# Running maxima of attention scores: one VectorE instruction over two PSUM banks in place of one per bank

## The chip, the cores and the metric

The kernel runs on one core of a Trainium2 chip. The metric is the device time of one execution in microseconds (us). Engines are named as the profile names them: PE is TensorE's matrix multiplication and PEld its loading of weights, DVE is VectorE, ACT is ScalarE, POOL is GpSimd, SP is the engine that issues most DMAs. PSUM has eight banks of 128 partitions x 512 fp32 values.

## The reference

The input x has 4096 tokens of 256 features. All of it is one program:

```python
xn = layernorm(x)
s  = attention_block(xn)            # 16 heads of 16 features, causal, rotary q and k; then a 256-1024-256 network
g  = silu(mixture_of_experts(xn))   # 8 experts, top 2 with a capacity, and a shared network for the overflow
out = x + s * g

# inside attention_block, for each head
scores = where(key > query, -inf, q @ k.T / sqrt(16))
attn   = softmax(scores) @ v
```

Softmax needs for every query and head the maximum of its scores over the keys up to its own position. The change is in how those maxima are made.

## The kernel before, in words

The program has three stages: `project_tokens` (layer norm, q, k, v, the shared network), `attend` (attention, with the routing of the experts beside it) and `networks` (output projection and the networks). The change is in `attend` and its planner.

**Steps.** `attend` goes through 32 steps: 4 groups of 4 heads (`HG = 4`), and in each group the 8 blocks of 512 queries, in the order of `ORDER` (L711). Step (group, c) has the queries of block c and the keys of blocks 0 to c.

**Two passes.** Scores are computed twice. The *maximum pass* puts queries on the partitions. A job (j, heads, kc) multiplies 128 queries (j = 0 to 3) with the 512 keys of block kc into one PSUM bank (L1134), and DVE reduces the bank to one maximum per query (L1316). When all jobs of a step are reduced, `finish` (L1319 to L1331) folds them into one number per query and head and cuts it into two bf16 parts. PE turns these to rows (L1168), ACT copies them (L1265) and a DMA writes them beside the queries, so that the second pass has the maximum already subtracted. The *score pass* puts 128 keys on the partitions: a tile (key block, head) is one matmul into one of three banks (L1183), ACT takes its exponential into PB (L1289), and PE multiplies four heads' tiles with V, each head in 32 of the array's columns, into the bank PV (L1204). That last product I call the weighing. It can be done for all 512 queries of a key block at once, or in two halves.

**Diagonals.** Where kc = c, later keys must be hidden. Job j then has 128(j+1) keys, and two small matmuls (L1145; in the score pass L1188) add -1e30 above the diagonal. `diagonal_jobs` (L700) makes for j = 0, 1 jobs of two heads (t, t+2) side by side in one bank, for j = 2, 3 jobs of one head. The diagonal jobs are issued in twos.

**Row groups.** Heads 0 and 2 hold their features in rows 0 to 63 of the array, heads 1 and 3 in rows 64 to 127. So two matmuls of an even and an odd head can stream at once, two of the same parity cannot.

**PSUM.** Banks 0 to 2 hold score tiles, bank 3 the weighed sums, banks 4 to 7 (`MB = 4`, `MBANKS = 4`) maximum jobs in turn. PE waits on `reduced` before it writes a bank (L1130), DVE on `maxed` before it reduces one (L1315).

**The order on PE.** PE takes its instructions in the order in which they are written. `plan_products` (L764) chooses that order: after each score tile it says how many maximum jobs (`ask`) and how many halves of a weighing follow (L1248 to L1254). It walks through the score tiles and keeps a few states per cell of a model of PE, ACT and DVE (L790 to L872). `max_pass_pace` (L714) draws the path of how far the maximum pass should be at each tile, at most two steps (`AHEAD`) beyond the next; the plan keeps within `SPREAD` jobs of it, and weighing within `LAG` half blocks of the tiles. Before the first tile, all jobs of step 0 and `LEAD = 8` more are issued.

**Beside it.** Two counts for the routing (`COUNT_AT`, L929) use a bank of the maximum pass as a job of their own. POOL waits on `reduced` before it chooses experts, and between the rows that it sends (`SEND_AT`, `SEND_EVERY`, L1108).

Of the kernel before, what the change touches and what calls it, by code (L numbers as in the profile page):

```python
# [699 lines left out]
def diagonal_jobs(c):  # L700

    paired = TPC // 2
    wide = [(j, (t, t + 2), c) for j in range(paired) for t in range(2)]
    return wide + [(j, (h,), c) for j in range(paired, TPC) for h in range(HG)]


AHEAD = 2
COUNT_AT = (2, 5)
PREPARE, FIRST_SUMS = 26, 25
SEND_AT, SEND_EVERY = 8, 4  # L710
ORDER = ((3, 4, 2, 5, 1, 6, 0, 7), (0, 7, 1, 6, 2, 5, 3, 4), (4, 3, 5, 2, 6, 1, 7, 0), (7, 0, 6, 1, 5, 2, 4, 3))  # L711


def max_pass_pace(steps, units, jobs, j_base, lead):  # L714

    LS = len(steps)
    cost = [1.0 if j is None else len(hs) * (TPC if kc < steps[m][1] else j + 1) / TPC for m in range(LS) for j, hs, kc in jobs[m]]
    work = [0.0] + list(itertools.accumulate(cost))  # L720
    end = lambda m: j_base[min(m, LS)]
    order = [(i, k) for i in range(LS) for k in range(len(units[i]))]
    when = [0.0] + list(itertools.accumulate((TPC - units[i][k][1]) / TPC for i, k in order))
    least, most = [lead], [lead]
    for i, k in order:
        due = end(i + 2) if k >= len(units[i]) - 4 else 0
        least.append(max(least[-1], due))
        most.append(end(i + 1 + AHEAD))
    path, at = [work[lead]], 0
    while at < len(order):  # L730
        low, high, low_at, high_at = float("-inf"), float("inf"), at, at
# [12 lines left out]
    upto, count = [[] for _ in range(LS)], lead  # L744
    for (i, k), goal, lo, hi in zip(order, path[1:], least[1:], most[1:]):
        while count < hi and work[count + 1] <= goal + 0.5:
            count += 1
        count = max(count, lo)
        upto[i].append(count)
    return upto  # L750


LEAD = 8
RING = 3
LAG, SPREAD, KEPT_STATES = 4, 4, 5
WARM = 56
SWITCH, WEIGHTS, NARROW_WEIGHTS, MASK_WEIGHTS = 96, 107, 27, 14
COLUMN, TWO_PASS_COLUMN, TWO_PASSES = 0.4415, 1.667, 14
# [5 lines left out]
def plan_products(steps, units, jobs, j_base, starts, rows_at):  # L764
# [18 lines left out]
            low[n] = max(low[n], op_at(j_base[i + 2]))  # L783
    low[-1] = len(starts)
    for n in range(len(tiles) - 2, -1, -1):
        low[n] = min(max(low[n], low[n + 1] - 2), high[n])

    MODE, BEGUN, ENDED, ISSUED, ACT_AT, DVE_AT, OPS, HALVES, FREE, EXPD, SUMMED, PARTS, ROWS, SUMS = 0, 1, 3, 5, 6, 7, 8, 9, 10, 14, 17, 19, 20, 21

    def stream(x, mode, g, time, load, ready):  # L790
        at = x[ISSUED] if x[ISSUED] > ready else ready
# [20 lines left out]
    def job(x):  # L812
# [2 lines left out]
        x = x[:]  # L815
        first, m, (j, hs, kc) = starts[x[OPS]]
        x[OPS] += 1
        if j is None:
            reduce(x, stream(x, "whole", None, CH * COLUMN, NARROW_WEIGHTS, x[FREE]), CH)
        elif kc < steps[m][1]:  # L820
            reduce(x, stream(x, "rows", hs[0] % 2, CH * COLUMN, WEIGHTS, x[FREE]), CH)
        else:
            free, width = x[FREE:FREE + 2], P * (j + 1)
            for t in range(2):
                for _ in hs:
                    stream(x, "rows", t, width * COLUMN, WEIGHTS, free[t])
            for _ in range(2):
                made = [stream(x, "rows", t, TILE * len(hs) * COLUMN, MASK_WEIGHTS, 0) for t in range(2)]
            for t in range(2):
                reduce(x, made[t], width * len(hs))  # L830
        if x[OPS] == len(starts) or starts[x[OPS]][1] > m:
            x[DVE_AT] += FINISH
            x[PARTS] = x[DVE_AT]
# [46 lines left out]
    for n in range(len(tiles)):  # L880
# [9 lines left out]

        for back in front:
            x = score(back[0], n)
            for before in range(4):
                x = job(x) if before and x else x
                y = x
                for count in range(3):
# [18 lines left out]
def attend(nc, io, scratch, keep):  # L915
# [9 lines left out]
    steps = [(group, c) for group in range(NG) for c in ORDER[group]]  # L925
    LS = len(steps)
    units = [key_blocks(c) for _, c in steps]
    jobs = [[(j, (h,), kc) for kc in range(c) for j in range(TPC) for h in range(HG)] + diagonal_jobs(c) for _, c in steps]
    for i, m in enumerate(COUNT_AT):  # L929
        jobs[m].append((None, (), i))  # L930
    s_base = [1 + sum(HG * len(u) + 1 for u in units[:i]) for i in range(LS + 1)]
    u_base = [sum(len(u) for u in units[:i]) for i in range(LS + 1)]
    j_base = [sum(len(j) for j in jobs[:i]) for i in range(LS + 1)]
    rows_at = lambda i: len(units[i]) - 3 if len(units[i]) > TPC else 0
    starts = [(j_base[m] + n, m, job) for m in range(LS) for n, job in enumerate(jobs[m])
              if n % 2 == 0 or job[0] is None or job[2] < steps[m][1]]
    plan = plan_products(steps, units, jobs, j_base, starts, rows_at)
    made = list(itertools.accumulate(halves for _, halves in plan))
    sums_behind = {next((n for n, count in enumerate(made) if count >= 2 * u_base[i + 1]), None): i for i in range(LS)}
# [3 lines left out]
    with ExitStack() as ctx:  # L943
# [13 lines left out]
        later_kq = [sb(f"later_kq{half}", [P, P], BF16) for half in range(2)]  # L957
        hide = sb("hide", [P, 2, TILE], BF16)
        ps = ctx.enter_context(nc.psum_tensor("psB", [P, 8, CH], F32))
        SB, PV, MB, MBANKS = 3, 3, 4, 4  # L960
        q_in = [sem(f"q_in{s}") for s in range(4)]
        kv_in = [[sem(f"kv{w}_in{c}") for c in range(NC)] for w in range(2)]
        v_in = [sem(f"v{w}_in") for w in range(2)]
# [14 lines left out]
        with nc.Block() as block:  # L978
# [134 lines left out]

            @block.tensor
            def _(pe):
                def max_job(i, off, job):

                    j, hs, kc = job
                    if j is None:
                        pe.wait_ge(reduced, off - MBANKS + 1)  # L1120
                        return count(pe, ps[:, MB + off % MBANKS, :], kc)
                    group, c = steps[i]
                    w = group % 2
                    width = CH if kc < c else P * (j + 1)
                    if hs[0] == 0 and j == 0 and kc == 0:
                        pe.wait_ge(q_in[i % 4], 128 * (i // 4 + 1))
                    if hs[0] == 0 and j == 0:
                        pe.wait_ge(kv_in[w][kc], 96 * (group // 2 + 1) + picks_due(w, kc))
                    if off >= MBANKS:
                        pe.wait_ge(reduced, off - MBANKS + 1)  # L1130
                    bank = MB + off % MBANKS
                    for at, h in enumerate(hs):
                        rows, b = slice(TILE * (h % 2), TILE * (h % 2) + KROWS), h // 2
                        mm = nc.tensor.matmul(ps[:, bank, at * width:(at + 1) * width], QS[rows, i % 4, b, j * P:(j + 1) * P],  # L1134
                                              KS[w][rows, b, kc * CH:kc * CH + width], start=(at == 0), stop=(kc < c))
                    return mm

                def hide_later_keys(off, job, half):

                    j, hs, _ = job  # L1140
                    t, n, width = hs[0] % 2, len(hs), P * (j + 1)
                    first = width - P + TILE * half
                    out = ps[:, MB + off % MBANKS, 0:n * width].rearrange("p (h n) -> p h n", h=n)[:, :, first:first + TILE]
                    rows = slice(TILE * t, TILE * (t + 1))
                    return nc.tensor.matmul(out, later_qk[half][rows, :], hide[rows, 0:n, :], start=False, stop=(half == 1))  # L1145

                def max_jobs(off, i, job):

                    j, _, kc = job
                    if j is None or kc < steps[i][1]:  # L1150
                        max_job(i, off, job).then_inc(maxed, 1)
                        return
                    both = jobs[i][off - j_base[i]:off - j_base[i] + 2]
                    for n, job in enumerate(both):
                        max_job(i, off + n, job)
                    for half in range(2):
                        for n, job in enumerate(both):
                            mm = hide_later_keys(off + n, job, half)
                            if half == 1:
                                mm.then_inc(maxed, 1)  # L1160

                def max_rows(i, s, used, need):

# [142 lines left out]
            def _(dve):  # L1306
                def reduce_job(m, off, job):
                    j, hs, kc = job
                    if j is None:
                        dve.wait_ge(maxed, off + 1)  # L1310
                        take_counts(ps[:, MB + off % MBANKS, :], kc).then_inc(reduced, 1)
                        return
                    n, w = len(hs), CH if kc < steps[m][1] else P * (j + 1)
                    first = HG * j + hs[0]
                    dve.wait_ge(maxed, off + 1)  # L1315
                    nc.vector.tensor_reduce(MX[:, m % 4, first:first + 2 * n - 1:2, kc], ps[:, MB + off % MBANKS, 0:n * w].rearrange("p (h n) -> p h n", h=n),  # L1316
                                            AX.X, ALU.max).then_inc(reduced, 1)

                def finish(m):  # L1319

# [511 lines left out]
```

## Time and profile before

| | us |
|---|---|
| device time, median of 3 runs | 2216.81 |
| device time, lowest and highest | 2216.16, 2216.96 |
| span of the profiled execution, first to last instruction | 2219.8 |
| PE busy | 2132.8 (96%) |
| DVE busy | 1919.5 (86%) |
| ACT busy | 1511.5 (68%) |
| the reductions of L1316 alone | 1291.3 |

The profile gives one execution, and its own time only as the span; the span is 3.0 us above the median of the timed runs. Busy times are unions over an engine's instructions, so that two that overlap are counted once; "mean ns of one" is the duration of one instruction, and where successive ones overlap it is more than the distance from one start to the next. The ends of matmuls are modelled.

### The profile page before, as it was taken

How to read it: one execution, taken by the hardware profiler on the slowest of the kernel's cores; microseconds unless marked ns; L12 is line 12 of the kernel's file. 1: busy time of each engine (PE TensorE's matmuls, PEld its weight loads, DVE VectorE, ACT ScalarE, POOL GpSimd, SP SyncE). 2: the span in 40 equal slices, each digit the busy share in tenths (PEclk: the TensorE clock that was granted, in tenths of full speed). 3: DMA queues.
4: the chain of work that ended last, by engine and by line, in shares of the span. 5: the costliest groups of instructions: out<-in, count | busy, mean ns of one | idle time of the engine just before them, and what ended most of it. 6: DMA issues, size and time to landing. Idle time of an engine off the chain costs nothing. (4 is left out here: it accounts for less than half of the span.)

```text
span 2219.8 us, 50108 instructions
## 1 busy us (share of the span) xinstructions
PE 2132.8 (96%) x18836; PEld 1325.0 (60%) x18836; DVE 1919.5 (86%) x3755; ACT 1511.5 (68%) x2930; POOL 214.7 (10%) x287
## 2 busy tenths in 40 slices
PE   2999996999999999999999999999999989999998
PEld 2898984545444445444444444444444468888998
DVE  6888886899999999999999999988888436677887
ACT  3533330477887888888888888888888855555443
POOL 3111111010021300000000000000000000001544
PEclk9999996899999999999999999999999999999999
DMA  6232327112101111010002120011000035542322
GB/s 159 86 142 87 139 91 149 39 36 70 30 19 47 53 47 47 25 47 12 13 16 67 36 74 23 2 23 33 6 19 8 5 115 178 155 150 68 113 76 85
DMA packets 138306, 143.78 MB, mean 65 GB/s; under 512 B 36168, under 2 KB 101320, under 8 KB 137976
## 3 DMA queue, kind: packets, MB, share of 16 engines
q1 hardware_dynamic: 132624, 129.68, 20.6%
q0 software_dynamic: 3072, 8.39, 1.1%
q10 hardware_dynamic: 2432, 3.28, 0.5%
q8 instruction: 119, 1.95, 0.4%
q14 instruction: 59, 0.48, 0.1%
HBM read 88.17 MB, written 51.02 MB: 63 GB/s over the span
## 5 line engine op out<-in xcount | busy, mean ns | idle before, releaser
L1316 DVE TENSOR_REDUCE attn_MX<-psB 128x1 f32<-128x512 f32 (+3 forms) x2176 | 1291.3, 665 | 89.5 <-PE psB L1134 74.5
L1289 ACT ACTIVATE attn_PB<-psB 128x512 f32<-128x512 f32 (+3 forms) x2304 | 1133.3, 563 | 224.6 <-PE psB L1183 140.1
L1183 PE MATMUL psB<-attn_QS,KS 52*128 52x512 f32 (+3 forms) x1152 | 381.0, 435 | 2.0 <-ACT attn_PB L1289 1.0
L1134 PE MATMUL psB<-KS,attn_QS 52*128 52x512 f32 (+3 forms) x1152 | 363.7, 441 | 19.9 <-DMA KS<-picking_rows 17.6
L1183 PE MATMUL psB<-attn_QS,attn_KS 52*128 52x512 f32 (+3 forms) x1152 | 358.5, 445 | 0.9 <-ACT attn_PB L1289 0.5
L1134 PE MATMUL psB<-attn_KS,attn_QS 52*128 52x512 f32 (+3 forms) x1152 | 327.5, 413 | 0.0
L1204 PE MATMUL psB<-attn_PB,attn_V 128*32 128x256 f32 (+5 forms) x3888 | 317.1, 408 | 0.2
L1204 PE MATMUL psB<-attn_PB,V 128*32 128x256 f32 (+5 forms) x3856 | 316.7, 410 | 0.6 <-ACT attn_PB L1289 0.2
L1183 PEld LDWEIGHTS psB<-attn_QS,KS 52*128 52x128 f32 x1152 | 176.4, 184 | 218.0 <-ACT attn_PB L1289 193.5
L1183 PEld LDWEIGHTS psB<-attn_QS,attn_KS 52*128 52x128 f32 x1152 | 166.1, 184 | 217.8 <-ACT attn_PB L1289 195.3
L1134 PEld LDWEIGHTS psB<-KS,attn_QS 52*128 52x128 f32 x1152 | 179.0, 191 | 56.6 <-DVE attn_MX L1316 33.3
L1134 PEld LDWEIGHTS psB<-attn_KS,attn_QS 52*128 52x128 f32 x1152 | 166.1, 185 | 3.3 <-DVE attn_MX L1316 0.9
L1204 PEld LDWEIGHTS psB<-attn_PB,attn_V 128*32 128x32 f32 x3888 | 82.2, 108 | 111.6 <-issue 68.2
L1204 PEld LDWEIGHTS psB<-attn_PB,V 128*32 128x32 f32 x3856 | 81.2, 108 | 110.9 <-issue 70.9
L471 ACT ACTIVATE proj_HT<-psA,proj_SB 128x512 f32<-128x512 f32 x64 | 44.1, 689 | 124.0 <-PE psA L43 115.3
L1188 PE MATMUL psB<-attn_hide,attn_later_kq 64*128 64x64 bf16 x1024 | 100.3, 196 | 0.0
L1578 ACT ACTIVATE HT_dense<-ps_dense,B_dense 128x512 f32<-128x512 f32 x64 | 44.0, 688 | 81.3 <-PE ps_dense L43 76.5
L43 PE MATMUL ps_experts<-KS 128*128 128x512 f32 x384 | 90.8, 396 | 5.6 <-SPq L1422 5.6
L43 PE MATMUL ps_dense<-KS 128*128 128x512 f32 x384 | 91.0, 397 | 5.1 <-SPq L1414 5.1
L43 PEld LDWEIGHTS ps_experts<-KS 128*128 128x128 f32 x384 | 73.1, 192 | 21.6 <-ACTq L1551 6.5
L43 PEld LDWEIGHTS ps_dense<-KS 128*128 128x128 f32 x384 | 73.1, 192 | 20.5 <-ACTq L1551 5.3
L1111 POOL TENSOR_TENSOR KS<-W,KS 128x512 fp32r<-128x512 f32 x4 | 5.1, 1282 | 783.7 <-ACT KS L1298 783.7
(241 smaller groups left out, 3138.9 us busy)
## 6 DMA issues: line engine op xcount, KB each, us to landing
W<-in_w SPq DMA_DIRECT2D x18, 1024.0 KB, 5.5
qk_parts<-proj_PT SPq DMA_DIRECT2D x32, 512.0 KB, 2.8
attn_QS<-qk_parts SPq DMA_DIRECT2D x192, 64.0 KB
v_rows<-proj_VA SPq DMA_DIRECT2D x32, 256.0 KB, 2.0
attn_KS<-qk_parts SPq DMA_DIRECT2D x96, 64.0 KB, 2.7
KS<-qk_parts SPq DMA_DIRECT2D x90, 64.0 KB, 3.0
XN<-in_x SPq DMA_DIRECT2D x8, 512.0 KB, 9.6
rows_by_place<-proj_ZR SPq DMA_DIRECT2D x32, 128.0 KB, 2.4
```

The source lines that it names most:

```text
L43: mm = nc.tensor.matmul(out, pick_l(lhs[l], b), pick_r(rhs[r], b), start=(at == 0), stop=(at == len(terms) - 1))
L471: nc.scalar.activation(HT[:, f % 4, :], ps[:, TB + f % 4, :], ACT.Gelu, bias=SB1[:, f:f + 1]).then_inc(h_act, 1)
L1111: nc.gpsimd.tensor_tensor(quarter(keep["W1L"], q), quarter(keep["W1"][:, :, :], q), quarter(keep["W1H"], q).bitcast(F32), ALU.subtract)
L1134: mm = nc.tensor.matmul(ps[:, bank, at * width:(at + 1) * width], QS[rows, i % 4, b, j * P:(j + 1) * P], KS[w][rows, b, kc * CH:kc * CH + ...
L1183: mm = nc.tensor.matmul(ps[:, s % SB, r * P:CH], KS[w][rows, b, kb * P:(kb + 1) * P], QS[rows, i % 4, b, r * P:CH], start=True, stop=(kb < ...
L1188: mm = nc.tensor.matmul(ps[:, s % SB, r * P + TILE * half:r * P + TILE * (half + 1)], later_kq[half][rows, :], hide[rows, 0, :], start=Fal ...
L1204: mm = nc.tensor.matmul(ps[32 * h:32 * (h + 1), PV, cols], V[w][:, kb, 32 * h:32 * (h + 1)], PB[:, u % RING, h, cols], start=(k == 0 and f ...
L1289: nc.scalar.activation(PB[:, u % RING, h, r * P:CH], ps[:, s % SB, r * P:CH], ACT.Exp, scale=HD ** -0.5).then_inc(expd, 1)
L1316: nc.vector.tensor_reduce(MX[:, m % 4, first:first + 2 * n - 1:2, kc], ps[:, MB + off % MBANKS, 0:n * w].rearrange("p (h n) -> p h n", h=n ...
L1578: nc.scalar.activation(HT[:, f, :], ps[:, f % 4, :], ACT.Gelu, bias=bias).then_inc(h_act, 1)
```

## The change

A job of the maximum pass now has two heads (h, h+1), one even and one odd, and takes a pair of banks: the even head's scores in the first, the odd head's in the second. One `tensor_reduce` reads both banks (1024 columns) and writes two maxima. The four banks are two such pairs in turn. On the diagonal, j = 0 and j = 1 become one job of all four heads each, j = 2 and j = 3 two jobs of two heads. Semaphores `maxed` and `reduced` count pairs. `ask(1)` now issues two heads' matmuls, with one wait ahead of them. The planner's constants and its model follow (a job costs twice as much, `LEAD` and `SPREAD` are halved, `KEPT_STATES` doubled, at most two jobs between tiles in place of three), and `SEND_EVERY` is halved since `reduced` counts half as fast.

```diff
@@ diagonal_jobs @@
-    wide = [(j, (t, t + 2), c) for j in range(paired) for t in range(2)]
-    return wide + [(j, (h,), c) for j in range(paired, TPC) for h in range(HG)]
+    wide = [(j, tuple(range(HG)), c) for j in range(paired)]
+    return wide + [(j, (h, h + 1), c) for j in range(paired, TPC) for h in range(0, HG, 2)]
-SEND_AT, SEND_EVERY = 8, 4
+SEND_AT, SEND_EVERY = 8, 2
@@ max_pass_pace @@
-        while count < hi and work[count + 1] <= goal + 0.5:
+        while count < hi and work[count + 1] <= goal + 1.0:
-LEAD = 8
+LEAD = 4
-LAG, SPREAD, KEPT_STATES = 4, 4, 5
+LAG, SPREAD, KEPT_STATES = 4, 2, 10
@@ plan_products, job(x) @@
+        free = x[FREE]
...
-        elif kc < steps[m][1]:
-            reduce(x, stream(x, "rows", hs[0] % 2, CH * COLUMN, WEIGHTS, x[FREE]), CH)
         else:
...
+            for h in hs:
+                made = stream(x, "rows", h % 2, width * COLUMN, WEIGHTS, free)
+            for _ in range(2 if diagonal else 0):
+                for t in range(2):
+                    made = stream(x, "rows", t, TILE * len(hs) // 2 * COLUMN, MASK_WEIGHTS, 0)
+            reduce(x, made, width * len(hs))
@@
-            for before in range(4):
+            for before in range(3):
@@ attend @@
-    jobs = [[(j, (h,), kc) for kc in range(c) for j in range(TPC) for h in range(HG)] + diagonal_jobs(c) for _, c in steps]
+    jobs = [[(j, (h, h + 1), kc) for kc in range(c) for j in range(TPC) for h in range(0, HG, 2)] + diagonal_jobs(c) for _, c in steps]
-        SB, PV, MB, MBANKS = 3, 3, 4, 4
+        SB, PV, MB, MPAIRS = 3, 3, 4, 2
@@ PE @@
+                def max_jobs(off, i, job):
                     j, hs, kc = job
+                    if off >= MPAIRS:
+                        pe.wait_ge(reduced, off - MPAIRS + 1)
+                    first_bank = MB + 2 * (off % MPAIRS)
...
                     for at, h in enumerate(hs):
                         rows, b = slice(TILE * (h % 2), TILE * (h % 2) + KROWS), h // 2
+                        mm = nc.tensor.matmul(ps[:, first_bank + h % 2, at // 2 * width:(at // 2 + 1) * width], QS[rows, i % 4, b, j * P:(j + 1) * P],
                                               KS[w][rows, b, kc * CH:kc * CH + width], start=(at < 2), stop=(kc < c))
...
+                    mm.then_inc(maxed, 1)
@@ DVE @@
-                    nc.vector.tensor_reduce(MX[:, m % 4, first:first + 2 * n - 1:2, kc], ps[:, MB + off % MBANKS, 0:n * w].rearrange("p (h n) -> p h n", h=n),
-                                            AX.X, ALU.max).then_inc(reduced, 1)
+                    out = MX[:, m % 4, first:first + 2 * n, kc].rearrange("p (b t) -> p t b", t=2)
+                    scores = ps[:, first_bank:first_bank + 2, 0:n * w].rearrange("p t (b n) -> p t b n", b=n)
+                    if n == 1:
+                        out, scores = MX[:, m % 4, first:first + 2, kc], ps[:, first_bank:first_bank + 2, 0:w]
+                    nc.vector.tensor_reduce(out, scores, AX.X, ALU.max).then_inc(reduced, 1)
```

## Rows read from the trace of the kernel before

**Rows 1.** The page's first two parts: busy time by engine, and PE and DVE in forty slices, in tenths.

```profile
PE 2132.8 (96%) x18836; PEld 1325.0 (60%) x18836; DVE 1919.5 (86%) x3755; ACT 1511.5 (68%) x2930; POOL 214.7 (10%) x287
...
PE   2999996999999999999999999999999989999998
...
DVE  6888886899999999999999999988888436677887
```

**Rows 2.** Busy time by stretch: start:end, length, then busy time (instructions) of PE, PEld, DVE, ACT, POOL; granted clock.

```profile
360.00:405.00 45.00, 44.06 (x149) 24.95 (x148) 40.46 (x71) 1.87 (x2) 0.00 (x0) 0.50 0.71 133
405.00:1450.00 1045.00, 1039.26 (x10765) 502.04 (x10762) 1016.08 (x1769) 867.28 (x1761) 52.30 (x87) 1.00 0.14 36
1450.00:1745.00 295.00, 294.47 (x2968) 137.54 (x2966) 253.73 (x432) 251.43 (x522) 5.13 (x4) 1.00 0.08 16
1745.00:1795.00 50.00, 48.63 (x466) 21.23 (x466) 5.45 (x7) 44.36 (x91) 0.00 (x0) 1.00 0.03 6
1795.00:2220.00 425.00, 407.74 (x2560) 369.04 (x2560) 313.83 (x664) 211.91 (x328) 91.21 (x104) 0.98 0.40 123
```

**Rows 3.** The same stretches for line 1316 alone, DVE's reductions.

```profile
360.00:405.00 45.00, 39.97 (x68) 0.50 0.71 133
405.00:1450.00 1045.00, 1000.49 (x1695) 1.00 0.14 36
1450.00:1745.00 295.00, 250.59 (x414) 1.00 0.08 16
```

**Rows 4.** Groups of instructions by line and shape: busy, mean ns, idle before.

```profile
L1316 DVE TENSOR_REDUCE attn_MX<-psB 128x1 f32<-128x512 f32 x1920 | 1168.7, 681 | 82.5 <-PE psB L1134 74.5 <-PE psB L1145 4.2
L1316 DVE TENSOR_REDUCE attn_MX<-psB 128x1 f32<-128x384 f32 x128 | 63.3, 549 | 2.9 <-PE psB L1145 2.4
L1316 DVE TENSOR_REDUCE attn_MX<-psB 128x2 f32<-128x512 f32 x64 | 41.2, 686 | 3.0 <-PE psB L1145 2.8
L1204 PE MATMUL psB<-attn_PB,V 128*32 128x256 f32 x2752 | 215.6, 390 | 0.5 <-ACT attn_PB L1289 0.2
L1204 PE MATMUL psB<-attn_PB,attn_V 128*32 128x256 f32 x2832 | 220.5, 390 | 0.1
L1204 PE MATMUL psB<-attn_PB,V 128*32 128x512 f32 x576 | 76.8, 604 | 0.0
L1204 PE MATMUL psB<-attn_PB,attn_V 128*32 128x512 f32 x536 | 71.4, 604 | 0.1
```

**Rows 5.** Timeline of DVE, 1085 to 1100 us: start, length, what, count merged.

```profile
1084.88 15.79 DVE L1316 TENSOR_REDUCE attn_MX<-psB 128x1 f32<-128x512 f32 x26
```

**Rows 6.** Timeline of PE in the same stretch, and around 1004 us.

```profile
1090.81 0.50 PE L1183 MATMUL psB<-attn_QS,attn_KS 52*128 52x512 f32 x1
...
1091.71 0.64 PE L1204 MATMUL psB<-attn_PB,attn_V 128*32 128x256 f32 x8
1092.28 0.50 PE L1183 MATMUL psB<-attn_QS,attn_KS 52*128 52x512 f32 x1
...
1092.93 0.64 PE L1204 MATMUL psB<-attn_PB,attn_V 128*32 128x256 f32 x8
1093.50 0.50 PE L1183 MATMUL psB<-attn_QS,attn_KS 52*128 52x512 f32 x1
...
1003.89 1.06 PE L1204 MATMUL psB<-attn_PB,attn_V 128*32 128x512 f32 x8
1004.89 0.38 PE L1183 MATMUL psB<-attn_QS,attn_KS 52*128 52x256 f32 x1
```

**Rows 7.** Timeline at the start of the maximum pass, all engines.

```profile
359.19 1.22 PE L1134 MATMUL psB<-KS,attn_QS 52*128 52x512 f32 x4 [17.60 <-DMA KS<-picking_rows]
359.99 3.68 DVE L1316 TENSOR_REDUCE attn_MX<-psB 128x1 f32<-128x512 f32 x6 [17.94 <-PE psB L1134]
360.73 0.29 PEld L1134 LDWEIGHTS psB<-KS,attn_QS 52*128 52x128 f32 x1 [1.04 <-DVE attn_MX L1316]
```

**Rows 8.** Who waited for whom, 1450 to 1745 us: total, times, longest.

```profile
DVE attn_MX L1316 <- PE psB L1134: 34.6, 51, 2.2
```

More of the change, by code:

```diff
@@ L718, in max_pass_pace @@
     LS = len(steps)
-    cost = [1.0 if j is None else len(hs) * (TPC if kc < steps[m][1] else j + 1) / TPC for m in range(LS) for j, hs, kc in jobs[m]]
+    cost = [2.0 if j is None else len(hs) * (TPC if kc < steps[m][1] else j + 1) / TPC for m in range(LS) for j, hs, kc in jobs[m]]
     work = [0.0] + list(itertools.accumulate(cost))
@@ L785, in plan_products @@
     for n in range(len(tiles) - 2, -1, -1):
-        low[n] = min(max(low[n], low[n + 1] - 2), high[n])
-    MODE, BEGUN, ENDED, ISSUED, ACT_AT, DVE_AT, OPS, HALVES, FREE, EXPD, SUMMED, PARTS, ROWS, SUMS = 0, 1, 3, 5, 6, 7, 8, 9, 10, 14, 17, 19, 20, 21
+        low[n] = min(max(low[n], low[n + 1] - 1), high[n])
+    MODE, BEGUN, ENDED, ISSUED, ACT_AT, DVE_AT, OPS, HALVES, FREE, EXPD, SUMMED, PARTS, ROWS, SUMS = 0, 1, 3, 5, 6, 7, 8, 9, 10, 12, 15, 17, 18, 19
     def stream(x, mode, g, time, load, ready):
@@ L817, in job @@
         x[OPS] += 1
+        free = x[FREE]
         if j is None:
-            reduce(x, stream(x, "whole", None, CH * COLUMN, NARROW_WEIGHTS, x[FREE]), CH)
-        elif kc < steps[m][1]:
-            reduce(x, stream(x, "rows", hs[0] % 2, CH * COLUMN, WEIGHTS, x[FREE]), CH)
-        else:
[L823 to L830, printed above, removed]
+            reduce(x, stream(x, "whole", None, CH * COLUMN, NARROW_WEIGHTS, free), CH)
+        else:
+            diagonal = kc == steps[m][1]
+            width = P * (j + 1) if diagonal else CH
+            for h in hs:
[4 more added lines that the diff above has]
+            reduce(x, made, width * len(hs))
         if x[OPS] == len(starts) or starts[x[OPS]][1] > m:
@@ L934, in attend @@
     rows_at = lambda i: len(units[i]) - 3 if len(units[i]) > TPC else 0
-    starts = [(j_base[m] + n, m, job) for m in range(LS) for n, job in enumerate(jobs[m])
-              if n % 2 == 0 or job[0] is None or job[2] < steps[m][1]]
+    starts = [(j_base[m] + n, m, job) for m in range(LS) for n, job in enumerate(jobs[m])]
     plan = plan_products(steps, units, jobs, j_base, starts, rows_at)
@@ L1115, in _ @@
             def _(pe):
-                def max_job(i, off, job):
+                def max_jobs(off, i, job):
                     j, hs, kc = job
+                    if off >= MPAIRS:
+                        pe.wait_ge(reduced, off - MPAIRS + 1)
+                    first_bank = MB + 2 * (off % MPAIRS)
                     if j is None:
-                        pe.wait_ge(reduced, off - MBANKS + 1)
-                        return count(pe, ps[:, MB + off % MBANKS, :], kc)
+                        count(pe, ps[:, first_bank, :], kc).then_inc(maxed, 1)
+                        return
                     group, c = steps[i]
@@ L1124, in max_job @@
                     width = CH if kc < c else P * (j + 1)
-                    if hs[0] == 0 and j == 0 and kc == 0:
-                        pe.wait_ge(q_in[i % 4], 128 * (i // 4 + 1))
                     if hs[0] == 0 and j == 0:
+                        if kc == 0:
+                            pe.wait_ge(q_in[i % 4], 128 * (i // 4 + 1))
                         pe.wait_ge(kv_in[w][kc], 96 * (group // 2 + 1) + picks_due(w, kc))
-                    if off >= MBANKS:
-                        pe.wait_ge(reduced, off - MBANKS + 1)
@@ L1131, in max_job @@
-                    bank = MB + off % MBANKS
                     for at, h in enumerate(hs):
                         rows, b = slice(TILE * (h % 2), TILE * (h % 2) + KROWS), h // 2
[L1134 to L1160, printed above, removed]
+                        mm = nc.tensor.matmul(ps[:, first_bank + h % 2, at // 2 * width:(at // 2 + 1) * width], QS[rows, i % 4, b, j * P:(j + 1) * P],
+                                              KS[w][rows, b, kc * CH:kc * CH + width], start=(at < 2), stop=(kc < c))
@@ new lines, in max_jobs @@
+                    if kc == c:
+                        n = len(hs) // 2
+                        for half in range(2):
+                            for t in range(2):
+                                first = width - P + TILE * half
+                                out = ps[:, first_bank + t, 0:n * width].rearrange("p (h n) -> p h n", h=n)[:, :, first:first + TILE]
+                                rows = slice(TILE * t, TILE * (t + 1))
+                                mm = nc.tensor.matmul(out, later_qk[half][rows, :], hide[rows, 0:n, :], start=False, stop=(half == 1))
@@ L1308, in reduce_job @@
                     j, hs, kc = job
+                    first_bank = MB + 2 * (off % MPAIRS)
+                    dve.wait_ge(maxed, off + 1)
                     if j is None:
-                        dve.wait_ge(maxed, off + 1)
-                        take_counts(ps[:, MB + off % MBANKS, :], kc).then_inc(reduced, 1)
+                        take_counts(ps[:, first_bank, :], kc).then_inc(reduced, 1)
                         return
-                    n, w = len(hs), CH if kc < steps[m][1] else P * (j + 1)
+                    n, w = len(hs) // 2, CH if kc < steps[m][1] else P * (j + 1)
                     first = HG * j + hs[0]
-                    dve.wait_ge(maxed, off + 1)
-                    nc.vector.tensor_reduce(MX[:, m % 4, first:first + 2 * n - 1:2, kc], ps[:, MB + off % MBANKS, 0:n * w].rearrange("p (h n) -> p h n", h=n),
-                                            AX.X, ALU.max).then_inc(reduced, 1)
+                    out = MX[:, m % 4, first:first + 2 * n, kc].rearrange("p (b t) -> p t b", t=2)
[3 more added lines that the diff above has]
+                    nc.vector.tensor_reduce(out, scores, AX.X, ALU.max).then_inc(reduced, 1)
                 def finish(m):
```

## The prediction, made before the changed kernel was run

> **What bounds the kernel now.** I read the page's first two parts first [rows 1]. PE is 96% busy and DVE 86%, and both stand at 9 through the middle of the kernel. An average says little here, so I cut the span into stretches [rows 2]. The attention stage begins with 45 us in which DVE reduces the first maxima and there is nothing to score; then 1045 us (405 to 1450) in which PE is busy for 1039, DVE for 1016 and ACT for 867; then 295 us (1450 to 1745) in which PE is still full but DVE falls to 254 (86%); then 50 us of the last scores. After 1795 us come 425 us of networks that the change doesn't touch, as it doesn't touch the first 359 us.
>
> From 405 to 1450 us DVE works 97% of the time, nearly all of it in line 1316: 1695 reductions [rows 3]. I take their cost from the distance between starts, since they overlap: 26 in 15.79 us, so (15.79 - 0.68) / 25 = 0.604 us [rows 5]; the first six go at (3.68 - 0.68) / 5 = 0.600 [rows 7]. 1695 x 0.60 = 1017 us: DVE's pace is this stretch's pace.
>
> PE's 99% is a union of overlapping instructions with modelled ends, so I read its cycle from the timeline [rows 6]. At 1092.28 us begins a block of four row-tiled matmuls (two scores, two maxima), at 1092.93 half a weighing, and at 1093.50 the next block: 1.22 us for two tiles and two jobs, 0.65 for the rows and 0.57 for the half weighing. The block before has six matmuls and takes 1.47 us with its half: two more matmuls cost 0.25. A whole weighing takes 1004.89 - 1003.89 = 1.00 us in place of 2 x 0.57. So per key block of four heads (four tiles, four jobs, full width) PE needs 2 x 1.22 = 2.44 us with halves, and 0.65 + 2 x 0.25 + 1.00 = 2.15 us with a whole weighing. Eight matmuls make one weighing: (2752 + 2832) / 8 = 698 halves of 256 columns, (576 + 536) / 8 = 139 whole ones [rows 4], so of 349 + 139 blocks 28% are whole. PE's mean is 2.44 - 0.28 x 0.29 = 2.36 us, DVE's 4 x 0.60 = 2.40. The two stand 2% apart. That is the centre of this case: DVE is the bound, and PE is right behind it.
>
> **What the change removes.** A reduction's duration is 681 ns for 512 columns and 549 for 384 [rows 4], so 132 ns for 128 columns, and 528 for 512. By the shape 128x2<-128x512 (686 ns) a second inner row costs 5 ns. Of the distance of 0.60 us that leaves 0.60 - 0.53 = 0.07 us that don't depend on columns; I take 0.065 for the 5 ns. A reduction over two banks then starts the next 0.60 + 0.53 = 1.13 us later, in place of 1.20 for two. No row shows one of 1024 columns from PSUM. The bounds: it could save nothing (0) or at most the whole fixed 0.07; I take 0.065, as the slope between the widths is even. Half the reductions go:
> - 360 to 405 us: 34 x 0.065 = 2.2 us, all on the path.
> - 405 to 1450 us: 848 x 0.065 = 55.1 us, on the path as far as PE follows.
> - 1450 to 1745 us: 207 x 0.065 = 13.5 us, beside PE's work, so nothing: DVE already waited 34.6 us for PE there [rows 8].
>
> The Trainium skill bears on this size: "VectorE: DVE Perf Modes", section on the TRN2 errata, gives a PSUM-source operation 120 cycles beside one per column, at 0.96 GHz 125 ns. By that page's figure the first two items would be an estimated 882 x 0.125 = 110 us. The distances in the timeline leave room for 0.07 us only, and I go by them.
>
> **What it does to PE.** The matmuls, their columns and the exponentials are the same. The first and last stretches aside, PE must now do a key block in 4.52 / 2 = 2.26 us of DVE's time, and with today's mix it needs 2.36. There are two ways out. One is more whole weighings: 2.44 - x * 0.29 = 2.26 needs x = 0.62 where it is 0.28 now. The planner is free to choose them, within `LAG` and what ACT has ready; ACT, at 867 of 1045 us, would be at 88%. The other is pairing: a job now always brings one matmul for each row group, so that no job streams alone. In 1450 to 1745 us, where fewer jobs per tile are asked, single jobs were left over by parity; there an even number may give back a few us; I take 2, between 0 and 8.
>
> Mixed as today, PE gives 2.36 against the 2.40 of now, 1.7% of 1045 = 18 us. With 62% whole, DVE's whole 55. I expect the planner to go part of the way, as its model weighs both engines, and that where two engines are equally full each waits a little for the other: 32 us, somewhat below the middle (36) of the two.
>
> **What it does to the waits.** Four single banks become two pairs, and this can cost. A bank is free 0.06 us after its reduction ends (359.99 + 0.68 to 360.73), and at full clock its matmul takes 0.50 us to the next start of a reduction [rows 6, 7]. Before, a bank's reduction starts at 0 and ends at 0.68, the bank is full again at 1.24 at the earliest and needed at 4 x 0.60 = 2.40: a slack of 1.16, more than a whole weighing's 1.00. After, a pair's reduction ends at 0.68 + 0.53 = 1.21, the pair is full at 1.77 and needed at 2 x 1.13 = 2.26: a slack of 0.49. If the pair comes free just as a half weighing begins, DVE waits 0.57 - 0.49 = 0.08 us; at a whole one 0.51. At most that is 698 x 0.08 + 139 x 0.51 = 127 us, at least 0, since a plan can issue a pair last before each weighing and again right after. The next wait in line is thus DVE on `maxed` across whole weighings, the very ones that PE needs more of. Behind a matmul that waits on `reduced` the score tiles queue, and ACT behind them. At the start the granted clock is 0.50, the 1.2 GHz level [rows 2]; from the first matmul to the first reduction it is 359.99 - 359.19 = 0.80 us, so a pair is full at 1.21 + 0.86 = 2.07, still ahead of 2.26: the start stays DVE's.
>
> The skill speaks against the change here: "PSUM — Partial Sum Buffer", section on bank collisions, says that no two engines may touch a bank's same quadrant at once, so a bank's writer must be kept off until the reader is done. With pairs, TensorE is kept off two banks for the whole 1.21 us and not off one for 0.68. No row here shows a pair, and the slacks above stand without the page.
>
> Routing, SP's loads and stores and POOL's rows count the same work by pairs. `move_rows` and the loads of q and k hang on score tiles. POOL is under 10% busy; nothing on the path waits for it. I cost these at 0, with 1 us either way.
>
> **The sum.** 2.2 + 32 + 2 = 36 us off the profiled execution's 2219.8 gives 2183.8. The timed median lies 3.0 below the span, so 2180.8, rounded to 2181. Its own range is 2166 to 2200.
>
> **Rivals.**
> *Full gain.* The planner finds over 60% whole weighings and places pairs around them: 2.2 + 55.1 + up to 8 = 65, so 2152 to 2162. For it: ACT has room, and the model knows all the costs. Against it: in 1450 to 1745 us DVE was 14% idle already, and the mix did not bring the tiles faster; something beside DVE holds the pace there.
> *PE takes over at today's mix.* 2.2 + 18 less some waits, 10 to 20 us off, so 2197 to 2208. For it: the steady cycle of halves takes 1.22 us whatever DVE does, already longer than 1.13. Against: the planner chose it when DVE's cycle was 1.20 and nothing was to be had.
> *Two pairs are too few, slower.* The mechanism is DVE starved across weighings: the reduction waits on `maxed` because the pair came free behind the point in PE's order where its matmuls could have gone. Its price is up to 0.51 us for each of 139 whole and 0.08 for each of 698 half weighings. It decides from the point at which these waits exceed 57 us, 45% of the 127. At 60% to 80% of it, 76 to 102 us against 57 saved, the time is 19 to 45 us longer: 2236 to 2262; just past the point 2217 to 2236. For it: the slack falls below half. Against: each wait is one that the planner's model sees and prices.
> *The reduction over two banks costs as much as two* (a hidden cost per bank): nothing gained in DVE, some waits added: 2217 to 2230.
>
> **Chances.** Forecast 0.47, full gain 0.14, PE takes over 0.16, two pairs too few 0.17, no saving per instruction 0.06. A measurement of this kernel tells 0.2%, 4.4 us, from no change. The last two put some 0.07 within 4.4 us of 2217 and 0.16 above, so faster 0.77, same 0.07, slower 0.16. The range must leave out 2 in 10: little below 2153, and most of the slower cases above 2220; 2153 to 2220.
>
> **What would show it.** The reduction of 128x2 from 128x1024: duration near 1.21 us, distance of starts 1.13; 1.20 would be the last rival. The maximum pass over 360 to 1745 us shortened by some 36 us, with PE still at 99%. Whole weighings up from 139 (1112 matmuls of 512 columns): above 200 with DVE idle under 5% is the forecast, unchanged is "PE takes over". DVE's wait for L1134's successor in 405 to 1450 us: up to 30 us in the forecast, over 57 for the slower case. I would be wrong in the mechanism if the time fell while the distance between reductions did not, or if ACT became the engine that the others wait for.

## The result, and the profile after

The changed kernel takes 2240.5 us (median of 4 executions, 2238.7 to 2262.6) and the kernel before 2216.5: a ratio of 1.013, with a 95% interval of 1.009 to 1.017. It is 24 us slower, where I had forecast 36 us faster.

The page of the changed kernel, busy time by engine:

```profile
PE 2142.2 (96%) x18692; PEld 1300.8 (58%) x18692; DVE 1875.0 (84%) x2667; ACT 1516.9 (68%) x2930; POOL 214.9 (10%) x287
```

Its groups by line and shape (busy, mean ns of one, idle before them), the reductions and the whole weighings:

```profile
L1302 DVE TENSOR_REDUCE attn_MX<-psB 128x2 f32<-128x1024 f32 x960 | 1130.2, 1221 | 124.8 <-PE psB L1132 108.2 <-PE psB L1141 10.6
L1302 DVE TENSOR_REDUCE attn_MX<-psB 128x2 f32<-128x768 f32 x64 | 60.0, 955 | 15.8 <-PE psB L1141 15.1
L1302 DVE TENSOR_REDUCE attn_MX<-psB 128x4 f32<-128x1024 f32 x32 | 39.2, 1224 | 12.1 <-PE psB L1141 11.5
L1302 DVE TENSOR_REDUCE attn_MX<-psB 128x4 f32<-128x512 f32 x32 | 22.0, 687 | 2.5 <-PE psB L1141 2.0
...
L1186 PE MATMUL psB<-attn_PB,attn_V 128*32 128x512 f32 x608 | 81.1, 604 | 0.3 <-issue 0.2
L1186 PE MATMUL psB<-attn_PB,V 128*32 128x512 f32 x504 | 67.1, 605 | 0.0
```

The saving is there: DVE is busy 44 us less [rows 1], a reduction of 1024 columns takes 1.22 us. But its idle time before the reductions went from 89.5 us (82.5 + 2.9 + 3.0 of it in [rows 4]) to 155.2. The whole weighings are (608 + 504) / 8 = 139, as many as before.

The totals don't say where it was lost. `finish` folds a step's maxima in one short instruction per step, which makes a clock of milestones. Here are the ones of steps 7, 10 and 31 in DVE's timeline, of the kernel before and then of the changed one:

```profile
692.65 0.29 DVE L1326 TENSOR_REDUCE attn_NM<-attn_MX 128x16 f32<-128x128 f32 x1
799.55 0.19 DVE L1326 TENSOR_REDUCE attn_NM<-attn_MX 128x16 f32<-128x32 f32 x1
1745.28 0.22 DVE L1326 TENSOR_REDUCE attn_NM<-attn_MX 128x16 f32<-128x64 f32 x1
```

```profile
684.38 0.29 DVE L1311 TENSOR_REDUCE attn_NM<-attn_MX 128x16 f32<-128x128 f32 x1
790.49 0.19 DVE L1311 TENSOR_REDUCE attn_NM<-attn_MX 128x16 f32<-128x32 f32 x1
1764.76 0.22 DVE L1311 TENSOR_REDUCE attn_NM<-attn_MX 128x16 f32<-128x64 f32 x1
```

At step 10 the change is 9.1 us ahead, at step 31 it is 19.5 us behind: it wins in the first third and loses 28.6 us in the rest. So the stretch must be cut where the sign turns.

A caution on these clocks: the profiled execution of the kernel before is some 5 us longer than a usual one. Its span is 2219.8, while executions of this kernel that take 2216 us have spans of 2214.5. So a lead in milestones over it is up to 5 us too large and a lag up to 5 us too small; what a kernel gains or loses between two milestones is the surer reading.

By stretch (columns as in [rows 2]), first the kernel before, then the changed one over the same steps, to the end of step 10 and of step 24:

```profile
405.00:799.00 394.00, 388.89 (x3833) 189.09 (x3830) 383.02 (x669) 309.06 (x626) 52.30 (x87) 1.00 0.15 41
799.00:1446.00 647.00, 646.38 (x6885) 310.37 (x6881) 629.22 (x1091) 555.50 (x1129) 0.00 (x0) 1.00 0.13 32
```

```profile
400.00:790.00 390.00, 386.95 (x3930) 181.02 (x3929) 368.23 (x349) 309.64 (x627) 52.46 (x87) 1.00 0.15 42
790.00:1461.00 671.00, 670.57 (x6676) 306.65 (x6672) 611.91 (x567) 558.20 (x1129) 0.00 (x0) 1.00 0.12 31
```

In the second of these, PE is busy for all of 647 us and all of 671, for the same work. DVE is at 97% before and 91% after. Of the 28.6 us, 24 are lost here.

PE's and DVE's timeline of the changed kernel at 1123 us shows both ends of the new wait:

```profile
1122.76 1.22 DVE L1302 TENSOR_REDUCE attn_MX<-psB 128x2 f32<-128x1024 f32 x1
1122.88 0.61 PE L1186 MATMUL psB<-attn_PB,attn_V 128*32 128x512 f32 x4
...
1123.76 0.40 PE L1132 MATMUL psB<-KS,attn_QS 52*128 52x512 f32 x2
...
1124.04 0.59 PE L1132 MATMUL psB<-KS,attn_QS 52*128 52x512 f32 x2
...
1124.20 2.36 DVE L1302 TENSOR_REDUCE attn_MX<-psB 128x2 f32<-128x1024 f32 x2 [0.22 <-PE psB L1132]
```

A whole weighing runs until about 1123.4. The pair asked for behind it (1123.76) reaches DVE at 1124.20, 0.22 us late. The next job starts at 1124.04, 0.06 us after the other pair's reduction ends at 1122.76 + 1.22 = 1123.98. The view names no wait there; from the two times I take it that PE waited for that pair, and PE can't go past such a wait. DVE then waits for PE and PE for DVE within one microsecond. Two reductions take 2.36, so they start 1.14 us apart, as computed (1.13).

**How executions scatter.** In some executions the granted clock, at its lower level while the first maxima are made (about 347 to 405 us before), returns there for 7 to 55 us, mostly soon after, which costs up to some 20 us (of the changed kernel's four, three with a mean clock of 0.982 took 2238.7 to 2240.5 us and one with 0.968 took 2262.6), so I give the median and, where it differs, the time of executions with a mean clock of 0.980 or more.

### The profile page after: what moved, and what is told of

It is laid out like the page before. It is cut to its first block and busy times, and to the rows that moved or that the text cites. A ratio compares the mean times of both kernels' runs of the same rounds, so it can differ in the third digit from the quotient of the medians.

```text
span 2238.7 us, 48732 instructions
## 1 busy us (share of the span) xinstructions
PE 2142.2 (96%) x18692; PEld 1300.8 (58%) x18692; DVE 1875.0 (84%) x2667; ACT 1516.9 (68%) x2930; POOL 214.9 (10%) x287
## 5 line engine op out<-in xcount | busy, mean ns | idle before, releaser
L1302 DVE TENSOR_REDUCE attn_MX<-psB 128x2 f32<-128x1024 f32 (+2 forms) x1088 | 1246.0, 1190 | 155.2 <-PE psB L1132 108.2
L1165 PE MATMUL psB<-attn_QS,KS 52*128 52x512 f32 (+3 forms) x1152 | 343.9, 451 | 0.0
L1165 PE MATMUL psB<-attn_QS,attn_KS 52*128 52x512 f32 (+3 forms) x1152 | 331.0, 460 | 0.4 <-ACT attn_PB L1271 0.3
L1132 PE MATMUL psB<-KS,attn_QS 52*128 52x512 f32 (+3 forms) x1152 | 295.5, 436 | 32.6 <-DMA KS<-picking_rows 18.3
L1186 PE MATMUL psB<-attn_PB,V 128*32 128x256 f32 (+4 forms) x3848 | 322.7, 411 | 0.0
L1165 PEld LDWEIGHTS psB<-attn_QS,KS 52*128 52x128 f32 x1152 | 150.5, 184 | 222.1 <-ACT attn_PB L1271 206.1
L1165 PEld LDWEIGHTS psB<-attn_QS,attn_KS 52*128 52x128 f32 x1152 | 145.5, 183 | 222.7 <-ACT attn_PB L1271 203.3
L1132 PE MATMUL psB<-attn_KS,attn_QS 52*128 52x512 f32 (+3 forms) x1152 | 268.4, 403 | 0.2
L1132 PEld LDWEIGHTS psB<-KS,attn_QS 52*128 52x128 f32 x1152 | 137.7, 191 | 66.8 <-DVE attn_MX L1302 42.6
L1132 PEld LDWEIGHTS psB<-attn_KS,attn_QS 52*128 52x128 f32 x1152 | 134.1, 185 | 13.0 <-DVE attn_MX L1302 7.8
```

The lines of the kernel that those rows point to most:

```text
L1132: mm = nc.tensor.matmul(ps[:, first_bank + h % 2, at // 2 * width:(at // 2 + 1) * width], QS[rows, i % 4, b, j * P:(j + 1) * P], KS[w][row ...
L1165: mm = nc.tensor.matmul(ps[:, s % SB, r * P:CH], KS[w][rows, b, kb * P:(kb + 1) * P], QS[rows, i % 4, b, r * P:CH], start=True, stop=(kb < ...
L1186: mm = nc.tensor.matmul(ps[32 * h:32 * (h + 1), PV, cols], V[w][:, kb, 32 * h:32 * (h + 1)], PB[:, u % RING, h, cols], start=(k == 0 and f ...
L1302: nc.vector.tensor_reduce(out, scores, AX.X, ALU.max).then_inc(reduced, 1)
```

## The experiments

The kernel before was run beside each group, with medians of 2216.2 to 2218.0 us. Each experiment's planner is told of the edit and makes its order of PE's instructions anew, so the orders differ too; the diffs of e1 to e6 leave the planner's part out.

**e1, DVE's relief alone.**

```diff
-  tensor_reduce(MX[...], ps[:, MB + off % MBANKS, 0:n * w]...)
+  tensor_reduce(MX[...], ps[:, MB + off % MBANKS, skip:n * w]...)   # skip = 32 where w == 512; the planner knows
```

> The kernel before with its four single banks, in which each reduction of 512 columns reads 480 (32 keys of each 512 are left out of the maxima, and the exponent's scale is cut to a sixteenth so that nothing overflows). That takes 33 ns off each of 1920+ reductions, 63 us in all: the same relief for DVE as the change's 1088 x 0.065, with nothing else of the change. The prediction's own sum (PE follows part of the way): 30 us faster, about 2187. Theory 'DVE's relief is worth little, because PE's order, full from block to block, sets the pace together with it': 3 to 12 us faster, 2205 to 2214, with DVE's idle time before L1316's successor grown by most of the 63 us. If it is over 25 us faster, the change's loss comes wholly from the two pairs.

Measured: 2212.0 us, ratio 0.997 (0.996 to 0.998), 5 to 7 us faster. DVE's waits (total, times, longest), and then from its timeline the milestones of steps 10 and 31:

```profile
DVE attn_MX L1318 <- PE psB L1135: 114.4, 144, 18.7
DVE attn_MX L1318 <- PE psB L1146: 12.2, 38, 0.7
```

```profile
780.07 0.19 DVE L1328 TENSOR_REDUCE attn_NM<-attn_MX 128x16 f32<-128x32 f32 x1
...
1733.41 0.22 DVE L1328 TENSOR_REDUCE attn_NM<-attn_MX 128x16 f32<-128x64 f32 x1
```

19.5 us ahead of the kernel before at step 10, 11.9 at step 31, each up to 5 us too much. Steps 0 to 10 have 620 of the 1920 reductions of 512 columns, 20 us of relief: there it pays in full or nearly so. After step 10 it pays nothing, and 8 us are lost again. Two thirds of it, 42 of 63 us, turned into waits for PE (126.6 in place of 74.5 + 10.3). The loss is probably the new order's: see the count of blocks under e10.

**e7, twice that relief** (`skip = 64`).

> As e1, with 448 of 512 columns read: 67 ns off each of 1920, 128 us of DVE's time in all, four single banks. e1 gave 6 to 7 us for 64 us. If relief of DVE is worth little from the first microsecond on, another 3 to 6 us beyond e1, 2204 to 2210. If it was only in the way of a step, 25 us or more beyond it.

Measured: 2212.4 us, 0.998 (0.996 to 1.000). Another 64 us off DVE are worth nothing, where 3 to 6 were the least that I expected. At step 10 its trace stands at 780.39, e1's at 780.07: in the first third, too, the second 20 us of relief bought nothing (the clock was low for 7 us at 405 us in this execution, which can hide only a few). DVE isn't the bound of the whole.

**e5, more work for PE alone.**

```diff
-  for at, h in enumerate(hs):
+  for at, h in [(at, h) for at, h in enumerate(hs) for _ in range(TWICE(j) if kc < c else 1)]:   # TWICE(0) = 2, else 1
```

> The kernel before, in which the maximum jobs of j = 0 off the diagonal send their matmul twice (448 of 512 columns more, the result the same); the planner knows of them. If the two row groups share them evenly that is 448 x 0.25 / 2 = 56 us of PE's order at 0.25 us for two. DVE has nothing more to do. Theory 'PE is full, so it sets the pace with DVE': 35 to 56 us slower, 2253 to 2274. Rival 'DVE is the bound and PE has room': under 15 us slower.

Measured: 2262.1 us, 1.019 (1.015 to 1.023), and 2254.4 at a clock of 0.982: 38 to 46 us slower. The milestones of steps 7 and 31:

```profile
693.71 0.29 DVE L1329 TENSOR_REDUCE attn_NM<-attn_MX 128x16 f32<-128x128 f32 x1
...
1786.55 0.22 DVE L1329 TENSOR_REDUCE attn_NM<-attn_MX 128x16 f32<-128x64 f32 x1
```

Until step 7 the added matmuls, 14 of the 56 us, cost 1.1 us: PE had room. (e12's trace, with the same single banks until step 8, stands at 691.22 at step 7, so it is 2.5 us at most.) From there on they cost 40 us, of which up to 7 belong to the clock, low for 20 us from 695 us on in this execution. Three quarters of the added 56 us lie in steps 8 to 31, 42 us: they are paid nearly in full. e1 and e5 are the two halves of one statement: up to about step 8 DVE is the bound and PE has a little room, and after that PE is the bound.

**e2, three single banks.**

```diff
-        SB, PV, MB, MBANKS = 3, 3, 4, 4
+        SB, PV, MB, MBANKS = 3, 3, 4, 3
```

> The kernel before with three single banks for the maxima in place of four, nothing else. A bank is then needed 3 x 0.60 = 1.80 us after its reduction began and full at 1.24 at the earliest: a slack of 0.56 us, close to the two pairs' 0.49, but with single heads asked and reduced. Theory 'slack': slower by 20 us or more (2237 and up), with DVE waiting for PE well over the 90 us of before. Rival 'it is the coarseness of asking two heads at once, not the slack': within 8 us of before.

Measured: 2286.4 us, 1.029 (1.025 to 1.033); 2279.3 at a clock of 0.980. 63 us slower, with nothing coarser and nothing relieved. DVE's waits:

```profile
DVE attn_MX L1316 <- PE psB L1134: 92.0, 130, 17.8
DVE attn_MX L1316 <- PE psB L1145: 42.1, 113, 1.3
```

In this execution, at a clock of 0.970, they are 49 us longer than before's 84.8, but as DVE's work is the same, its idle time grows with the length whatever the cause. PE's order says more: 62 whole weighings in place of 139. Counted in PE's timeline, the weighings come in 1013 blocks (a block: weighings with no score or maximum matmul between them) in place of 874. At the prediction's 0.29 us that is 139 x 0.29 = 40 of the 63 us, an estimate. So a slack that is too small is paid mostly in PE's order. The slack by itself doesn't give the price: the change has the smaller one, 0.49 us, and loses 24.

**e3, asked by two, reduced singly.**

```diff
-  starts: n % 2 == 0 or job[0] is None or job[2] < steps[m][1]
+  starts: n % 2 == 0                      # every ask issues jobs off and off + 1, each with its own wait and bank
-                        max_job(i, off, job).then_inc(maxed, 1)
+                        max_job(i, off, job).then_inc(maxed, 1)
+                        max_job(i, off + 1, jobs[i][off - j_base[i] + 1]).then_inc(maxed, 1)
```

> The kernel before, four single banks, one reduction per bank, each bank waited for and freed by itself, but PE's order takes the jobs two heads at a time, as the change does. DVE has no relief. Theory 'coarseness': slower than before by about as much as the change and the relief that it lost, 15 to 30 us (2231 to 2247). Rival 'only the pair's long hold costs': within 5 us of before, since each bank is freed by itself.

Measured: 2248.0 us, 1.012 (1.009 to 1.015); 2241.8 at a clock of 0.981. 25 us slower at that clock though no bank is held longer. (The planner's `SPREAD` is halved for it, as in the change; that is part of what was tested.)

**e4, reduced by two, asked singly.**

```diff
+  if FUSED(m) and (off - j_base[m]) % 2 == 1: return
+  dve.wait_ge(maxed, off + 2)
+  nc.vector.tensor_reduce(out, ps[:, bank:bank + 2, 0:n * w], AX.X, ALU.max).then_inc(reduced, 2)
```

> One reduction over two banks, both freed together, as the change does, but PE's order asks for one head at a time, and a head's matmul needs only a pair that is free. DVE has the change's full relief. Theory 'coarseness of asking': as fast as before or up to 10 us faster (2206 to 2217). Theory 'hold of the pair': as slow as the change or slower, 2236 to 2250.

Measured: 2257.1 us, 1.017 (1.015 to 1.019). It has DVE's full relief and single asks and is slower than the change itself, beyond both of my ranges. The first head's bank can lie full here until the second is asked for, a hold that the change doesn't have. Both properties of a pair cost, each by itself, but 25 and 41 us don't add up to the change's 24: a pair that is reduced by two is better also asked by two.

**e6, the changed kernel with less to reduce.**

```diff
-  ps[:, first_bank:first_bank + 2, 0:w]
+  ps[:, first_bank:first_bank + 2, (64 if w == CH else 0):w]
```

> The changed kernel, in which each reduction over two banks of 512 reads 448 of each (64 keys of each 512 left out of the maxima, exponent's scale cut to a sixteenth): 133 ns off each of 960 and more, 128 us of DVE's time, and each pair is held 0.13 us less. Theory 'what holds the changed kernel is PE's coarse order and the release in twos, and DVE's own time little': 10 to 20 us faster than the changed kernel (2220 to 2230). Rival 'DVE's time is its bound again': over 50 us faster, below 2190.

Measured: 2232.1 us, 1.007 (1.004 to 1.009); 2227.7 to 2230.8 at 0.980 or more. 128 us less for DVE and a shorter hold give 10 to 13 us of the 24 back. The rest isn't DVE's time.

**e8 and e12, pairs in a part of the steps.** Both are built on the kernel before, with pairs (e3 and e4 together) where `m < 8`, or where `m >= 8`.

> Pairs as in the change (asked and reduced by two) in the first 8 of 32 steps, the single banks of before in the other 24. The trace of the changed kernel is 8 to 11 us ahead of before's at the end of step 8, and falls behind after that. Theory 'pairs win while more than one job per tile is asked and DVE is the bound, and lose where PE is': 5 to 11 us faster than before, 2206 to 2212. Rival 'the lead is a loan': within 3 us of before.

> The other half of e8: single banks in the first 8 steps, pairs (asked and reduced by two) in the last 24. Theory 'the loss is made in the later steps, where PE is the bound': slower than before by 20 to 32 us at a granted clock of 0.980 or more (2236 to 2248), level with before until step 8 and then falling behind by about 1 us per step. Rival 'the loss comes from the plan as a whole, wherever the pairs are': 5 to 15 us slower.

Measured, e8: 2230.4 us median, 1.005 (1.003 to 1.007); of its 12 executions, three at a mean clock of 0.981 took 2215.3 to 2215.9 us, nine at 0.969 to 0.974 took 2229 to 2234.5. At equal clock it is 1 us faster than before, where I expected 5 to 11: by the total the rival's range holds. Not so its mechanism, a lead that is lost again, as the milestones of steps 10 and 31 show:

```profile
792.51 0.19 DVE L1369 TENSOR_REDUCE attn_NM<-attn_MX 128x16 f32<-128x32 f32 x1
...
1738.85 0.22 DVE L1369 TENSOR_REDUCE attn_NM<-attn_MX 128x16 f32<-128x64 f32 x1
```

It is 7.0 us ahead at step 10 and 6.4 at step 31. The lead stays; most of it is the length of before's profiled execution. So pairs win little even in the first third.

Measured, e12: 2255.0 us, 1.018 (1.014 to 1.022), 39 us slower, more than the 20 to 32 that I expected:

```profile
797.20 0.18 DVE L1369 TENSOR_REDUCE attn_NM<-attn_MX 128x16 f32<-128x32 f32 x1
...
1780.08 0.22 DVE L1369 TENSOR_REDUCE attn_NM<-attn_MX 128x16 f32<-128x64 f32 x1
```

Level until step 10 (2.3 us ahead), 34.8 behind at the end. The place of the loss is shown. Its size isn't: the two halves add to 38 us and the whole change has 24. About 7 of these 14 us are the change's larger lead at step 10 (9.1 against 2.3) and 8 its smaller loss in steps 11 to 24 (24 us against 32). The orders of the planner differ, and why it loses less there stays open.

**e9, e10, e11, another choice of order.**

```diff
-                cost = max(x[ENDED:ENDED + 2]) + x[DVE_AT] + 0.5 * x[ACT_AT]
+                cost = max(x[ENDED:ENDED + 2]) + 0.25 * x[DVE_AT] + 0.25 * x[ACT_AT]
-LAG, SPREAD, KEPT_STATES = 4, 4, 5       # the changed kernel: 4, 2, 10
+LAG, SPREAD, KEPT_STATES = 4, 4, 20      # the changed kernel: 4, 2, 40
```

> The changed kernel with another choice among the planner's orders: PE's end weighs four times as much as DVE's and ACT's (0.25 and 0.25 in place of 1 and 0.5) and four times as many states are kept. The work, banks and waits are the change's. Theory 'PE is the bound in the later steps, so an order that is better for PE pays': 15 to 30 us faster than the changed kernel, 2211 to 2226. Rival 'the waits for the two pairs hold it whatever the order': within 8 us of it.

> The same two numbers changed in the kernel before (single banks). Theory 'PE is the bound': 12 to 25 us faster than before, 2192 to 2205, and the two replanned kernels differ by as much as the two that were not, 15 to 30 us: then the loss of the pairs isn't the search's fault. Rival 'the search handles pairs worse': the two replanned ones within 8 us of each other.

> Pairs in the first 8 steps and single banks after, with the same two numbers of the planner. e8 showed 1 us for the pairs at equal clock, so 0 to 5 us faster than e10.

Measured: e9 (the changed kernel) 2233.9 us, 1.007 (1.006 to 1.009), 7 us faster than the change, not the 15 to 30 expected and within the rival's 8. But none of its executions had a clock over 0.977, against the change's 0.982; the one that had 0.977 took 2226.8, 14 us faster, so this miss is not clear. e10 (the kernel before) 2202.8 us, 0.996 (0.993 to 0.998), three of four at a clock of 0.977 or 0.978. e11 (pairs in 8 steps) 2208.5, 0.996 (0.992 to 0.998), by the median 6 us slower than e10 where 0 to 5 faster was expected; one execution at a clock of 0.981 took 2195.1 us and the others had 0.970 to 0.972, so it decides nothing. The two replanned kernels, e9 and e10, are 31 us apart by the medians and 24 at an equal clock of 0.977, as far apart as the two that were not: under both settings of the search pairs lose as much. And e10 beats both kernels of this case by 14 and 38 us with a change of the planner alone. Two things changed in it, the weights and the states kept, and no run parts them.

What e10's order has is fewer blocks. Over steps 11 to 24, in kernels with single banks there, I counted blocks of weighings in PE's timeline: e10 395 in 641 us, before 415 in 647, e8 416 in 648, e7 441 in 656, e1 446 in 654. That is a line of 0.29 us for each block more, the price that the prediction read from two cycles. e1 and e7 have some 31 and 62 us less of DVE's work in it (937 reductions), and it doesn't show. (e2's 496 blocks took 681, 11 more than the line gives.) So in this stretch time goes by how often PE changes between rows and columns, an inference from orders that differ in other things too, and e1 probably lost its lead there because its new order, made for a faster DVE, has 31 blocks more.

## Why the prediction was wrong, step by step

*DVE's saving per instruction (0.065 us, 57 us on the path).* The size was right: 1.22 us long and 1.14 apart against the 1.21 and 1.13 of the text. The Trainium skill's figure for a PSUM-source operation ("VectorE: DVE Perf Modes", section on the TRN2 errata), by which it would have been 0.125, doesn't agree with this distance.

*"DVE's pace is this stretch's pace", 405 to 1450 us.* This is the step that failed. I read one stretch of 1045 us in which DVE was 97% busy. It has two parts. Until about step 8 a little more than one job is asked per tile (488 reductions to 447 score matmuls from 405 to 700 us, 1048 to 1105 from 799 to 1446) and DVE is the bound; after that PE is, and DVE at 97% was merely close. e1 and e5 show it from both sides. The relief alone, which I priced at 32 us of a possible 55, is worth 5 to 7 (e1), and doubling it nothing more (e7). And the sum has no term for what the pairs themselves cost, which turned a small gain into 24 us of loss. The row that should have warned me was in front of me: 1450 to 1745 us with DVE at 86% and PE full [rows 2, 8]. I named it as an argument against full gain and drew no more from it.

*"The planner goes part of the way to more whole weighings."* It did not: 139 before, 139 after. Why not, no run shows; the small slack is the likely reason. Nor is this number the right measure: e10 has 120 whole weighings and is the faster. Blocks are. In the stretch of steps 11 to 24 (647 us before, 671 after) the weighings come in 415 blocks before and 441 after. The 26 more cost 26 x 0.29 = 8 us.

*"Pairing gives a few us back."* The sign was wrong. A single job could fill the row group that an odd number of tiles left alone. A pair can't. Of the blocks of full-width score and maximum matmuls in the same stretch 11 of 265 had an odd number before and 70 of 278 after; each wastes half of the 0.25 us for two, so 59 x 0.125 = 7 us. That is an estimate from counts. e9 bears it out: its order has 417 blocks of weighings to e10's 395 and 116 odd ones to 8, by these prices 6 + 14 = 20 us, and the stretch takes 659 us to 641. Of the changed kernel's 24 us in this stretch 9 remain, which I put down to waits inside blocks, as the one at 1124.04; that is what is left over, not a measurement.

*The waits, 0 to 127 us.* The slacks rest on 0.50 us for filling a bank, which is the length of a score matmul in [rows 6] and not of a maximum job; in the changed trace a pair asked at 1123.76 is reduced from 1124.20, 0.44 us later, so they are about right. DVE's idle time before reductions grew by 66 us, within the bounds. But I charged only DVE for it. e2 shows that too small a slack is paid in PE's order, 63 us for a slack near the pair's. The rival "two pairs are too few" gave 2236 to 2262 and the time fell there, partly by luck; its mechanism is half of what happened. By its own working 66 us of waits against 57 saved are 9 us slower, not 24. It decided from 57 us of DVE's waits, as if their relief were still a gain to be used up, while for two thirds of the stage there was no such gain.

*The start* went nearly as computed: 1.7 us ahead at step 0 against 2.2.

## What to carry to other kernels

Before you price an engine's relief, cut its stretch where the work per step changes, and ask of each part what the next engine would do; an engine at 97% beside one at 99% need not be the bound. The cheap test is a pair of kernels, one that takes a few per cent of work from the one engine and one that gives some to the other, read at milestones and not by the total alone. Where a planner makes a new order for each of them, count what its order costs before you put a difference down to the edit. Where an order is written out for an engine that takes its instructions in turn, coarser units can cost twice, in slack and in what can be fitted together, even where they save instructions.

## What the runs showed of the hardware

A reduction over two banks costs what the slope over columns gives, with nothing more for the second bank: 1221 ns against 681 + 528 = 1209, and 1224 with four inner rows in place of two. A change of PE from row-tiled matmuls to column-tiled weighings and back costs about 0.29 us, by the five orders of 395 to 446 blocks under e10. The granted clock fell back to its lower level a second time in some executions and not in others of the same kernel, mostly at 405 to 430 us. By the mean clock, under 0.980, e8 had it in nine of twelve, the kernel before in six of 28 on one chip and six of 13 on another, and e4 in none of four. What decides it I don't know.
